# Statistics behind copies in the opening, one transpose as two transfers, and a last sum taken from PSUM: three small edits in an eight-core attention and feed-forward kernel

## Chip, cores and metric

The kernel runs on one Trainium2 chip, on 8 cores at once. Each core computes one of the eight sequences of the batch and the cores exchange nothing. The metric is the time of one execution on the device in microseconds, which is that of the slowest core.

## What is computed

Each core takes x of 2048 tokens by 1024 features. It applies a layernorm, a single-head causal attention in which the normalised x is itself the query, a residual sum, a second layernorm and a feed-forward block that widens to 16384 features:

```python
# layer 0, per sequence
kv = ln(x) @ W.T                      # K, V
scores = ln(x) @ K.T + causal mask
a = ln(x) + softmax(scores) @ V
x = x + a
n = ln(x)                             # second layernorm
z = rails(n)                          # 64 small blocks of 16 x 16, then 16 x 64, for 4 heads
x = x + gelu(z) @ w_cproj.T           # 16384 -> 1024
```

## The kernel before

Everything is written by hand, engine by engine, with semaphores. An engine works through its own list in the order written; a wait in front of an instruction holds all that is behind it in that list. Nothing is reordered.

The tokens are cut into 16 tiles of 128. `x_t` holds all tiles in f32 in SBUF and is updated in place.

**Opening.** SyncE (`sync_program`) loads the x tiles, the first four at once; tiles 4, 5 and 6 wait until chunks 1, 4 and 6 of the value weights `wv_bf` have landed, and 7 to 15 follow freely. GpSimd's queue loads the eight chunks of `wv_bf` first. It loads the eight chunks of the key weights `wk_bf` one at a time, each behind its own in-place scaling of an x tile, from tile 4 on. For each tile VectorE takes the statistics (`v_norm1`), ScalarE turns them into scale and shift and writes the normalised tile (`a_norm1`, `a_norm1_out`), TensorE transposes it (`t_norm_transpose`), VectorE copies the transpose to SBUF (`v_norm_out`, which TensorE's `t_values` waits for) and TensorE multiplies by `wv_bf`. VectorE and ScalarE share the copies of the values from PSUM (`v_values_out`, `a_values_out`). Tiles 12 to 15 are transposed by DMA instead. After the values come the keys, and with them small products for the feed-forward weights (`t_rail_weights`, line 550), which need two more loads, `abA` and `abB`; GpSimd issues these when the last values are done.

**Attention.** For tile q TensorE computes scores, VectorE the row maximum, ScalarE the exponentials `P`, a DMA transpose issued by SyncE makes `PT`, and TensorE multiplies by the values (`t_prob_values`, line 563). `v_attend` (line 886) adds the result to `x_t`. For the last tile the target of the transpose is `PT_last`, 16 blocks of 128 by 128.

**Feed-forward.** The final product is done by a Strassen-like scheme in 16 units (`u`) of 8 tile pairs (`pi`), seven products per pair, accumulated by VectorE into `x_t` and into a helper sum `U` by 128x512 additions from PSUM (`v_drain`, line 809). Products 1 and 6 share bank 0 of PSUM, 5 and 3 bank 1, 7 and 4 bank 2. The factors T1 and T3 are made by GpSimd, T2 and T4 of the first unit by VectorE (`v_T2`, line 814, waits for the load `whi`), and the factors S3, S1, S2, S4 by VectorE as well (lines 825 to 847). In the last unit `U` is added to three parts of each pair by GpSimd (`g_add_U`, line 296), and the parts are stored.

Of the last pair (`pi` = 127), before:

```python
v_drain(e, pi, 3, 0, U[:, 7, :])      # bank 0 into U
...
e.tensor_tensor(out=x_t[:, 15, 512:1024], in0=x_t[:, 15, 512:1024], in1=U[:, 7, :], ...)
e.wait_ge(g_fin, 22)                  # GpSimd: x_t[7, 512:1024] += U
v_drain(e, pi, 7, 1, x_t[:, 7, 512:1024])
e.wait_ge(g_fin, 23)                  # GpSimd: x_t[15, 0:512] += U
```

Of the kernel before, what the change touches and what calls it, by code (L numbers as in the profile page):

```python
# [10 lines left out]
ALU = mybir.AluOpType  # L11
# [4 lines left out]
NU = 16  # L16
# [5 lines left out]
def build_nc():  # L22
# [90 lines left out]
    d_y = sem("d_y")  # L113
    d_pt = [sem("d_pt0"), sem("d_pt1")]
    d_l1 = [sem("d_l1_%d" % q) for q in range(NT)]
    d_l2 = [sem("d_l2_%d" % q) for q in range(NT)]
# [63 lines left out]
    def sync_program(e):  # L180
        for q in range(NT):
            if 4 <= q <= 6:
                e.wait_ge(d_wv[(1, 4, 6)[q - 4]], 16)
            e.dma_start(out=x_t[:, q, :], in_=x_h[q * 128:(q + 1) * 128, :]).then_inc(d_x[q], 16)  # L184
# [4 lines left out]
        for q in range(NT + 5):  # L189
            if q < NT:  # L190
                e.wait_ge(a_exp, q + 1)
                if q == 15:
                    e.wait_ge(d_pt[1], of_tile(13))
                elif q >= 2:
                    e.wait_ge(p_pv, q - 1)
                e.dma_start_transpose(out=PT_of(q)[:, 0:q + 1, :],
                                      in_=P_of(q)[:, 0:(q + 1) * 128]).then_inc(d_pt[q % 2], 16)
            if q >= 5:
                t = q - 5
                e.wait_ge(g_xl2, t + 1)  # L200
                e.dma_start_transpose(out=xl_fm[:, :, t * 128:(t + 1) * 128],
                                      in_=xl2(t)).then_inc(d_l2[t], 16)
        for tt in range(7):
            e.wait_ge(g_fin, 3 * tt + 1)
            s_store(e, tt + 8, 512, 1024)
            e.wait_ge(g_fin, 3 * tt + 2)
            e.wait_ge(a_out, 8 * (NU - 1) + tt + 1)
            s_store(e, tt, 0, 1024)
            e.wait_ge(g_fin, 3 * tt + 3)
            s_store(e, tt + 8, 0, 512)  # L210
        e.wait_ge(v_u, 1)
        s_store(e, 15, 512, 1024)
        e.wait_ge(a_out, 8 * NU)
        s_store(e, 7, 0, 512)
        e.wait_ge(v_cpe, 48 * NU)
        s_store(e, 7, 512, 1024)
        e.wait_ge(v_cpe, 48 * NU + 1)
        s_store(e, 15, 0, 256)
        e.wait_ge(v_cpe, 48 * NU + 2)
        s_store(e, 15, 256, 512)  # L220
# [7 lines left out]
    def gpsimd_program(e):  # L228
# [15 lines left out]
        for q in range(NT):  # L244
# [3 lines left out]
                            scalar2=nmr[:, q:q + 1], op0=ALU.mult, op1=ALU.add).then_inc(g_t1, 1)  # L248
            if 4 <= q < 4 + NCH:
                c = q - 4  # L250
                e.dma_start(out=wk_bf[:, c, :], in_=wkT_h[c * 128:(c + 1) * 128, :]).then_inc(d_wk, 16)
# [14 lines left out]
        for Bk in range(NB - 4):  # L266
# [12 lines left out]
            if b == 2:  # L279
                e.wait_ge(v_s4, Bk + 2)  # L280
                g_T2(e, u)
                g_T4(e, u)
        for tt in range(7):
            pi = 8 * (NU - 1) + tt
# [5 lines left out]
            g_add_U(e, x_t[:, tt + 8, 0:512], tt)  # L290
        e.wait_ge(v_cpe, 6 * (8 * NU - 1) + 3)
        g_add_U(e, x_t[:, 7, 512:1024], 7)
        g_add_U(e, x_t[:, 15, 0:512], 7)

# [259 lines left out]
    def t_prob_values(e, q):  # L554
# [122 lines left out]
    def t_p4_halves(e, Bk, j):  # L677
        u, pi = Bk // 4, 2 * Bk + j
        e.wait_ge(v_cpe, 6 * pi + 4)
        t_half_product(e, 2, A22(Bk % 2), T4[u % 2], j, 0, False)  # L680
        e.wait_ge(v_cpe, 6 * pi + 5)
        t_half_product(e, 4, A22(Bk % 2), T4[u % 2], j, 256, False)
# [8 lines left out]
    def vector_program(e):  # L691
# [25 lines left out]
        v_norm1(e, 12)  # L717
        v_norm1(e, 13)
        v_norm_out(e, 9, 1)
        v_values_out(e, 7)  # L720
        v_norm1(e, 14)
        v_norm_out(e, 10, 0)
        v_values_out(e, 8)
        v_norm1(e, 15)
        v_norm_out(e, 11, 1)
        for q in range(9, NT):
# [18 lines left out]
        for Bk in range(NB):  # L745
            for j in range(2):
# [36 lines left out]
                if pi == 0:  # L783
                    e.wait_ge(v_x2, NT)
                    v_stats(e, NT - 1, v_bn2, v_aggr2)
        pi = 8 * NU - 1
        v_drain(e, pi, 1, 0, x_t[:, 7, 0:512])
        v_drain(e, pi, 2, 1, x_t[:, 15, 512:1024])
        v_drain(e, pi, 3, 0, U[:, 7, :])
        e.wait_ge(v_cpe, 6 * pi + 2)  # L790
        v_drain_half(e, pi, 4, 2, x_t[:, 15, 512:768])
        v_drain_half(e, pi, 5, 4, x_t[:, 15, 768:1024])
        e.wait_ge(v_cpe, 6 * pi + 5)
        e.tensor_tensor(out=x_t[:, 15, 512:1024], in0=x_t[:, 15, 512:1024], in1=U[:, 7, :],
                        op=ALU.add).then_inc(v_u, 1)
        e.wait_ge(g_fin, 22)
        v_drain(e, pi, 7, 1, x_t[:, 7, 512:1024])
        e.wait_ge(g_fin, 23)
        v_drain_half(e, pi, 8, 2, x_t[:, 15, 0:256])
        v_drain_half(e, pi, 9, 4, x_t[:, 15, 256:512])  # L800

    def v_drain_half(e, pi, n, bk, acc):
# [87 lines left out]
    def scalar_program(e):  # L890
        e.wait_ge(g_const, 1)
        a_table(e, AF.Ln, 0)
        for q in range(10):
# [7 lines left out]
            if 7 <= q < 10:  # L901
                a_values_out(e, q - 3)
        for q in range(10, NT, 2):
            a_norm1(e, q, q + 2)
            a_norm1_out(e, q)
            a_norm1_out(e, q + 1)
        for j in range(NCH):
# [165 lines left out]
```

## Time and profile before

| | us |
|---|---|
| median of 3 runs | 1092.78 (1091.28 to 1092.97) |
| the profiled execution, its own time | 1091.78 |
| span of its slowest core (core 1) | 1090.2 |
| TensorE busy in that span | 1075.9 (99%) |
| VectorE, ScalarE, GpSimd busy | 784.8, 474.1, 438.7 |

The time of an execution is that of the whole launch; the span is from the first to the last instruction of one core. Here they differ by 1.6 us. The even cores have spans of 1087.2 to 1088.1 us, the odd ones of 1089.3 to 1090.2. The granted TensorE clock is 1.000 on every core, the level of 2.4 GHz. Rows below give a start and a duration in microseconds from the core's own first instruction.

### The profile page before, as it was taken

What the parts mean: (1) busy time and instruction counts of PE and PEld (TensorE: products, weight loads), DVE (VectorE), ACT (ScalarE), POOL (GpSimd) and SP (SyncE); (2) the same over time, 40 slices, a digit from 0 to 9 for tenths busy, and PEclk for the clock granted to TensorE, in tenths of its full rate; (3) what the DMA queues carried; (4) which work ended last, traced back from release to release, by engine and by line L of the source; (5) the groups of instructions that cost most, each with busy time, mean ns of one, the idle gap of its engine ahead of it and who ended that gap; (6) DMA issues with size and microseconds to landing.
All of it is one profiled execution on the core that took longest, in us unless ns stands there. A gap on an engine that the chain in (4) does not pass through costs nothing.

```text
span 1090.2 us, 17780 instructions; the slowest of 8 cores (1087.2 to 1090.2 us)
## 1 busy us (share of the span) xinstructions
PE 1075.9 (99%) x5456; PEld 473.7 (43%) x5456; DVE 784.8 (72%) x1212; ACT 474.1 (43%) x605; POOL 438.7 (40%) x461
## 2 busy tenths in 40 slices
PE   7999999999999999999999999999999999999998
PEld 5444444443444444444444444444444444444443
DVE  3740355448887788878787778787778778888787
ACT  4814332245444444444444444444444444444442
POOL 3520011234636261626262635343443526161655
PEclk9999999999999999999999999999999999999999
DMA  9934044383540505040504132231405050405034
GB/s 192 251 64 74 13 58 69 64 126 61 87 78 1 78 1 78 1 78 1 78 9 70 24 55 38 41 52 27 73 6 78 1 78 1 78 1 78 2 124 185
DMA packets 66200, 67.47 MB, mean 62 GB/s; under 512 B 42048, under 2 KB 42304, under 8 KB 65856
## 3 DMA queue, kind: packets, MB, share of 16 engines
q0 software_dynamic: 21024, 39.86, 23.7%
q1 hardware_dynamic: 45088, 26.48, 10.1%
q8 instruction: 50, 0.82, 0.3%
q14 instruction: 38, 0.31, 0.1%
HBM read 88.08 MB, written 8.39 MB: 88 GB/s over the span
## 4 chain that ended last, share of the span: by engine, by line
PE 92%; DMA 5%; DVE 1%; issue 1%; POOL 0%; SPq 0%; POOLq 0%; DVEq 0%; ACT 0%; ACTq 0%
PE PS L595 71%; PE PS L537 5%; PE PS L496 5%; PE PS L563 4%; PE PS L587 4%; PE PS L480 2%; DMA wv_bf<-wvT 2%; DMA x_t<-x 2%; DMA PT_last<-P_hi 1%; SPq L184 0%; DVE x_t L809 0%; POOL wv_bf L238 0%; DVE negmax L877 0%; DVE bnst L854 0%; DVE bnst L855 0%
## 5 line engine op out<-in xcount | busy, mean ns | idle before, releaser
L809 DVE TENSOR_TENSOR x_t<-PS,x_t 128x512 f32<-128x512 f32 x638 | 437.2, 686 | 164.5 <-PE PS L595 162.0
L1033 ACT ACTIVATE h<-PS 128x2048 bf16<-128x2048 f32 x128 | 240.3, 1878 | 191.5 <-PE PS L587 191.5
L595 PE MATMUL PS<-T,h 128*128 128x512 bf16 x1020 | 262.4, 380 | 0.0
L321 POOL TENSOR_TENSOR T<-wlo 128x512 bf16<-128x512 bf16 x64 | 72.3, 1158 | 292.0 <-DVE S L847 284.3
L321 POOL TENSOR_TENSOR T<-whi,T 128x512 bf16<-128x512 bf16 x120 | 138.8, 1187 | 54.8 <-DVE S L847 52.6
L989 ACT COPY x_t<-PS 128x512 f32<-128x512 f32 x128 | 74.8, 584 | 185.5 <-PE PS L595 185.5
L595 PEld LDWEIGHTS PS<-T,h 128*128 128x128 bf16 x1020 | 94.7, 98 | 119.8 <-issue 14.2
L595 PE MATMUL PS<-whi,S 128*128 128x512 bf16 x512 | 131.3, 379 | 1.0 <-DVE x_t L809 0.9
L595 PE MATMUL PS<-whi,h 128*128 128x512 bf16 x512 | 132.0, 380 | 0.1
L595 PE MATMUL PS<-T,S 128*128 128x512 bf16 x512 | 131.4, 379 | 0.3 <-DVE x_t L809 0.2
L595 PE MATMUL PS<-wlo,h 128*128 128x512 bf16 x512 | 131.4, 379 | 0.0
L595 PE MATMUL PS<-wlo,S 128*128 128x512 bf16 x508 | 130.4, 379 | 0.0
L985 ACT COPY PS<-x_t 128x512 f32<-128x512 f32 x128 | 75.9, 593 | 81.3 <-DVE x_t L809 81.3
L809 DVE TENSOR_TENSOR U<-PS,U 128x512 f32<-128x512 f32 x120 | 81.4, 679 | 0.6 <-PE PS L595 0.6
L321 POOL TENSOR_TENSOR wlo<-whi,wlo 128x512 bf16<-128x512 bf16 x64 | 78.9, 1261 | 5.1 <-DMA whi<-wcT 3.0
L595 PEld LDWEIGHTS PS<-T,S 128*128 128x128 bf16 x512 | 49.9, 98 | 61.4 <-issue 1.7
L595 PEld LDWEIGHTS PS<-whi,S 128*128 128x128 bf16 x512 | 48.5, 97 | 64.5 <-issue 12.2
L595 PEld LDWEIGHTS PS<-wlo,h 128*128 128x128 bf16 x512 | 50.1, 98 | 60.4
L595 PEld LDWEIGHTS PS<-wlo,S 128*128 128x128 bf16 x508 | 49.6, 98 | 59.9 <-issue 0.2
L595 PEld LDWEIGHTS PS<-whi,h 128*128 128x128 bf16 x512 | 45.0, 98 | 59.8 <-issue 14.2
L304 POOL TENSOR_SCALAR xlroll<-x_t,rstd,nmr 128x1024 bf16<-128x1024 f32 x14 | 17.2, 1226 | 131.5 <-ACT nmr L1025 131.5
L310 POOL DMA_DIRECT2D wlo<-wcT x64 | 34.8, 560 | 66.8 <-PE PS L595 64.4
(88 smaller groups left out, 971.7 us busy)
## 6 DMA issues: line engine op xcount, KB each, us to landing
wlo<-wcT POOLq DMA_DIRECT2D x64, 256.0 KB, 7.4
whi<-wcT POOLq DMA_DIRECT2D x64, 256.0 KB, 11.2
x_t<-x SPq DMA_DIRECT2D x16, 512.0 KB, 10.2
y<-x_t SPq DMA_DIRECT2D x17, 256.0 KB, 2.1
y<-x_t SPq DMA_DIRECT2D x7, 512.0 KB, 2.7
wv_bf<-wvT POOLq DMA_DIRECT2D x8, 256.0 KB, 15.9
wk_bf<-wkT POOLq DMA_DIRECT2D x8, 256.0 KB, 8.8
abA<-abp POOLq DMA_DIRECT2D x1, 1024.0 KB, 10.5
```

Source lines behind the costliest of these rows:

```text
L310: e.dma_start(out=wlo[u % 2][:, i, :], in_=wc_h[zc * 128:(zc + 1) * 128, :]).then_inc(d_wlo[u % 2], 16)
L321: i = e.tensor_tensor(out=out[:, z, :], in0=a[:, z, :], in1=b[:, z, :], op=ALU.subtract)
L480: i = e.matmul(PS[:, po + eh * 512: po + eh * 512 + 512], xl_fm[:, c, qt * 128:(qt + 1) * 128], wv_bf[:, c, eh * 512:(eh + 1) * 512], star ...
L496: i = e.matmul(bank(bk + kbb), wk_bf[:, c, j * 128:(j + 1) * 128], xl_fm[:, c, t0:t0 + 512], start=(c == 0), stop=(c == NCH - 1))
L537: return e.matmul(PS[:, po:po + wdt], xl_fm[:, c, q * 128:(q + 1) * 128], kf[:, c, kb * 512:kb * 512 + wdt], start=(c == 0), stop=(c == NC ...
L563: i = e.matmul(bank(4 + 2 * (q % 2) + eh), PT_of(q)[:, kt, :], vt[:, kt, eh * 512:(eh + 1) * 512], start=(kt == 0), stop=(kt == q))
L587: i = e.matmul(bank(bk + zi).rearrange("p (s t) -> p s t", s=2), railw[r0:r0 + 32, cc, hh, :], rows[r0:r0 + 32], start=True, stop=True)
L595: i = e.matmul(bank(bk), A[:, z, j * 128:(j + 1) * 128], B[:, z, :], start=(first and z == 0), stop=(z == 3), skip_group_check=True)
L809: e.tensor_tensor(out=acc, in0=bank(bk), in1=acc, op=ALU.add).then_inc(v_cpe, 1)
L985: e.copy(out=bank(3), in_=x_t[:, pi % 8, 0:512]).then_inc(a_pre, 1)
L989: e.copy(out=x_t[:, pi % 8, 0:512], in_=bank(3)).then_inc(a_out, 1)
L1033: e.activation(out=h[Bk % 2][:, R % 2, :, :, :].rearrange("p z s t -> p z (s t)"), in_=bank(bk, 4).rearrange("p (z k) -> p z k", k=512), f ...
```

## The change

It makes three groups of edits.

1. *Opening.* On VectorE the copies `v_norm_out` 9 and `v_values_out` 7 go ahead of the statistics of tile 13, and likewise for tiles 14 and 15. ScalarE handles tiles 12 to 15 singly. The key weight chunks are issued behind tiles 7 to 14 instead of 4 to 11. The load of x tile 5 waits for chunk 5 of the value weights instead of chunk 4.
2. *Last probabilities.* `PT_last` is filled by two DMA transposes of 8 blocks each, with a semaphore of its own (`d_last`) for the second, for which TensorE waits in front of its 17th product.
3. *Last pair.* GpSimd adds the `U` of tile pair 7 as it stands after unit 14 at the start of the last unit. The last contribution, bank 0 after product 6, is added by VectorE straight from PSUM to the three parts (`v_drain_U`), and not written to `U`.

```diff
@@ sync_program @@
             if 4 <= q <= 6:
-                e.wait_ge(d_wv[(1, 4, 6)[q - 4]], 16)
+                e.wait_ge(d_wv[(1, 5, 6)[q - 4]], 16)
...
+                if q < 15:
+                    e.dma_start_transpose(out=PT_of(q)[:, 0:q + 1, :],
+                                          in_=P_of(q)[:, 0:(q + 1) * 128]).then_inc(d_pt[q % 2], 16)
+                else:
+                    e.dma_start_transpose(out=PT_last[:, 0:8, :], in_=P_of(15)[:, 0:1024]).then_inc(d_pt[1], 16)
+                    e.dma_start_transpose(out=PT_last[:, 8:16, :], in_=P_of(15)[:, 1024:2048]).then_inc(d_last, 16)
...
-        e.wait_ge(v_u, 1)
+        e.wait_ge(v_cpe, 48 * NU - 2)
         s_store(e, 15, 512, 1024)
@@ gpsimd_program @@
-            if 4 <= q < 4 + NCH:
-                c = q - 4
+            if 7 <= q < 7 + NCH:
+                c = q - 7
...
+        e.wait_ge(v_cpe, 48 * (NU - 1))
+        g_add_U(e, x_t[:, 15, 512:1024], 7)
+        g_add_U(e, x_t[:, 7, 512:1024], 7)
+        g_add_U(e, x_t[:, 15, 0:512], 7)
         for tt in range(7):
...
-        e.wait_ge(v_cpe, 6 * (8 * NU - 1) + 3)
-        g_add_U(e, x_t[:, 7, 512:1024], 7)
-        g_add_U(e, x_t[:, 15, 0:512], 7)
@@ t_prob_values @@
         for kt in range(q + 1):
+            if q == 15 and kt == 8:
+                e.wait_ge(d_last, 16)
@@ t_p4_halves @@
+        e.wait_ge(v_cpe, 6 * pi + 3)
+        t_half_product(e, 2, A22(Bk % 2), T4[u % 2], j, 0, False)
         e.wait_ge(v_cpe, 6 * pi + 4)
-        t_half_product(e, 2, A22(Bk % 2), T4[u % 2], j, 0, False)
-        e.wait_ge(v_cpe, 6 * pi + 5)
         t_half_product(e, 4, A22(Bk % 2), T4[u % 2], j, 256, False)
@@ vector_program @@
         v_norm1(e, 12)
-        v_norm1(e, 13)
         v_norm_out(e, 9, 1)
         v_values_out(e, 7)
-        v_norm1(e, 14)
+        v_norm1(e, 13)
         v_norm_out(e, 10, 0)
         v_values_out(e, 8)
+        v_norm1(e, 14)
+        v_norm_out(e, 11, 1)
         v_norm1(e, 15)
-        v_norm_out(e, 11, 1)
...
         v_drain(e, pi, 1, 0, x_t[:, 7, 0:512])
+        e.wait_ge(g_fin, 3)
         v_drain(e, pi, 2, 1, x_t[:, 15, 512:1024])
-        v_drain(e, pi, 3, 0, U[:, 7, :])
         e.wait_ge(v_cpe, 6 * pi + 2)
+        v_drain_U(e, pi, x_t[:, 15, 512:1024])
+        e.wait_ge(v_u, 1)
         v_drain_half(e, pi, 4, 2, x_t[:, 15, 512:768])
         v_drain_half(e, pi, 5, 4, x_t[:, 15, 768:1024])
-        e.wait_ge(v_cpe, 6 * pi + 5)
-        e.tensor_tensor(out=x_t[:, 15, 512:1024], in0=x_t[:, 15, 512:1024], in1=U[:, 7, :],
-                        op=ALU.add).then_inc(v_u, 1)
-        e.wait_ge(g_fin, 22)
+        v_drain_U(e, pi, x_t[:, 7, 512:1024])
+        v_drain_U(e, pi, x_t[:, 15, 0:512])
+        e.wait_ge(v_u, 2)
         v_drain(e, pi, 7, 1, x_t[:, 7, 512:1024])
-        e.wait_ge(g_fin, 23)
+        e.wait_ge(v_u, 3)
         v_drain_half(e, pi, 8, 2, x_t[:, 15, 0:256])
...
+    def v_drain_U(e, pi, acc):
+        e.wait_ge(p_cpz, 7 * pi + 3)
+        e.tensor_tensor(out=acc, in0=bank(0), in1=acc, op=ALU.add).then_inc(v_u, 1)
```

VectorE in the opening, from the statistics of tile 13 to the last copies of values. Before (three rows of statistics are one tile; L862 is `v_norm_out`, L868 `v_values_out`); the first three rows are tile 13:

```order
L854 BN_STATS bnst<-x_t 128x6
L855 BN_STATS bnst<-x_t 128x6
L857 BN_AGGR mv<-bnst 128x2
L862 COPY xl_fm<-PS 128x8x128
L868 CAST vt<-PS 128x1024
L854 BN_STATS bnst<-x_t 128x6
L855 BN_STATS bnst<-x_t 128x6
L857 BN_AGGR mv<-bnst 128x2
L862 COPY xl_fm<-PS 128x8x128
L868 CAST vt<-PS 128x1024
```

The same place now (L876 is `v_norm_out`, L882 `v_values_out`); here the statistics of tile 13 are the third to fifth row:

```order
L876 COPY xl_fm<-PS 128x8x128
L882 CAST vt<-PS 128x1024
L868 BN_STATS bnst<-x_t 128x6
L869 BN_STATS bnst<-x_t 128x6
L871 BN_AGGR mv<-bnst 128x2
L876 COPY xl_fm<-PS 128x8x128
L882 CAST vt<-PS 128x1024
L868 BN_STATS bnst<-x_t 128x6
L869 BN_STATS bnst<-x_t 128x6
L871 BN_AGGR mv<-bnst 128x2
```

The copy of tile 9's transpose and the copy of the values of tile 7 moved from behind tile 13's statistics to ahead of them.

VectorE at the end, the last pair. Before, from the second addition into `x_t` on (L804 is a half of 256 columns, L794 the addition of `U`):

```order
L809 TENSOR_TENSOR U<-PS,U 128x512 [waits p_cpz]
L804 TENSOR_TENSOR x_t<-PS,x_t 128x256 [waits v_cpe,p_cpz]
L804 TENSOR_TENSOR x_t<-PS,x_t 128x256 [waits p_cpz]
L794 TENSOR_TENSOR x_t<-x_t,U 128x512 [waits v_cpe]
L809 TENSOR_TENSOR x_t<-PS,x_t 128x512 [waits g_fin,p_cpz]
L804 TENSOR_TENSOR x_t<-PS,x_t 128x256 [waits g_fin,p_cpz]
L804 TENSOR_TENSOR x_t<-PS,x_t 128x256 [waits p_cpz]
```

The same place now (L814 is `v_drain_U`, L818 a half, L823 `v_drain`):

```order
L814 TENSOR_TENSOR x_t<-PS,x_t 128x512 [waits v_cpe,p_cpz]
L818 TENSOR_TENSOR x_t<-PS,x_t 128x256 [waits v_u,p_cpz]
L818 TENSOR_TENSOR x_t<-PS,x_t 128x256 [waits p_cpz]
L814 TENSOR_TENSOR x_t<-PS,x_t 128x512 [waits p_cpz] x2
L823 TENSOR_TENSOR x_t<-PS,x_t 128x512 [waits v_u,p_cpz]
L818 TENSOR_TENSOR x_t<-PS,x_t 128x256 [waits v_u,p_cpz]
L818 TENSOR_TENSOR x_t<-PS,x_t 128x256 [waits p_cpz]
```

VectorE has one instruction more, and the two waits on GpSimd (`g_fin`) near the end have become waits on its own results.

## Rows read from the trace of the kernel before

**Rows 1.** Spans and clocks of the cores.
```profile
core 1: 1090.2 us, clock 1.000
...
core 5: 1089.8 us, clock 1.000
```

**Rows 2.** Timeline, TensorE, core 1, opening: start, us, operation, [idle before <- releaser].
```profile
28.43 2.32 PE L480 MATMUL PS<-wv_bf,xl_fm 128*128 128x512 bf16 x10 [0.83 <-DMA wv_bf<-wvT]
...
52.94 1.89 PE L480 MATMUL PS<-wv_bf,xl_fm 128*128 128x512 bf16 x8 [1.03 <-DVE xl_fm L862]
...
78.00 17.43 PE L496 MATMUL PS<-xl_fm,wk_bf 128*128 128x512 bf16 x80
```

**Rows 3.** Timeline, VectorE, core 1, opening.
```profile
50.50 0.69 DVE L854 BATCH_NORM_STATS2 bnst<-x_t 128x6 f32<-128x512 f32 x1 [1.65 <-DMA x_t<-x]
...
52.01 0.67 DVE L862 COPY xl_fm<-PS 128x1024 bf16<-128x1024 bf16 x1
```

**Rows 4.** SyncE's issues of x tile 5 and of tiles 6 to 9, core 1.
```profile
20.41 0.33 SPq L184 DMA_DIRECT2D x_t<-x  x1
25.61 2.58 SPq L184 DMA_DIRECT2D x_t<-x  x4
```

**Rows 5.** Issue to landing of x tiles 4 and 5: KB, us.
```profile
x_t<-x SPq DMA_DIRECT2D x1, 512.0 KB, 8.7
...
x_t<-x SPq DMA_DIRECT2D x1, 512.0 KB, 8.1
```

**Rows 6.** Timeline, TensorE, core 5.
```profile
20.43 9.45 PE L480 MATMUL PS<-wv_bf,xl_fm 128*128 128x512 bf16 x42
...
31.55 1.89 PE L480 MATMUL PS<-wv_bf,xl_fm 128*128 128x512 bf16 x8 [0.19 <-DVE xl_fm L862]
...
94.39 0.62 PE L550 MATMUL PS<-abB,abA 128*128 128x128 bf16 x8 [0.84 <-DMA abB<-abp]
...
246.95 7.07 PE L563 MATMUL PS<-vt,PT_last 128*128 128x512 bf16 x32 [1.23 <-DMA PT_last<-P_hi]
```

**Rows 7.** Timeline, TensorE, core 1, last tile of the attention.
```profile
247.31 7.07 PE L563 MATMUL PS<-vt,PT_last 128*128 128x512 bf16 x32 [0.72 <-DMA PT_last<-P_hi]
```

**Rows 8.** SyncE's transpose into PT_last, core 1: start and time of issue.
```profile
238.40 5.42 SPq L196 DMA_TRANSPOSE PT_last<-P_hi  x1
```

**Rows 9.** Source line 201, transposes of 8 blocks, core 1: issue ns, landing.
```profile
L201 SPq DMA_TRANSPOSE xl_fm<-xlroll x14: 1217/1271/2288, 146.6 to 252.7; - x14
...
DMA to landing us min/median/max: 3.1/3.3/11.0
```

**Rows 10.** Timeline, VectorE, core 5: x tile 5, then ahead of the feed-forward.
```profile
27.82 0.69 DVE L854 BATCH_NORM_STATS2 bnst<-x_t 128x6 f32<-128x512 f32 x1 [1.73 <-DMA x_t<-x]
...
245.31 1.23 DVE L814 TENSOR_TENSOR T<-whi,T 128x2048 bf16<-128x2048 bf16 x1 [3.59 <-DMA whi<-wcT]
...
254.64 0.69 DVE L847 TENSOR_TENSOR S<-h,S 128x1024 bf16<-128x1024 bf16 x1 [0.17 <-DVE S L838]
255.25 0.68 DVE L809 TENSOR_TENSOR x_t<-PS,x_t 128x512 f32<-128x512 f32 x1
```

**Rows 11.** The same place, VectorE, core 1.
```profile
253.33 0.69 DVE L847 TENSOR_TENSOR S<-h,S 128x1024 bf16<-128x1024 bf16 x1 [0.17 <-DVE S L838]
255.34 0.69 DVE L809 TENSOR_TENSOR x_t<-PS,x_t 128x512 f32<-128x512 f32 x1 [1.32 <-PE PS L595]
```

**Rows 12.** Timeline, VectorE, core 1, the last pair.
```profile
1083.02 0.69 DVE L809 TENSOR_TENSOR U<-PS,U 128x512 f32<-128x512 f32 x1 [0.41 <-PE PS L595]
...
1084.47 1.19 DVE L794 TENSOR_TENSOR x_t<-x_t,U 128x512 f32<-128x512 f32 x1
1085.62 0.69 DVE L809 TENSOR_TENSOR x_t<-PS,x_t 128x512 f32<-128x512 f32 x1
1086.96 0.75 DVE L804 TENSOR_TENSOR x_t<-PS,x_t 128x256 f32<-128x256 f32 x2 [0.66 <-POOL x_t L296]
```

**Rows 13.** TensorE's last two products, core 1.
```profile
1085.35 1.04 PE L686 MATMUL PS<-T,h 128*128 128x256 bf16 x8
```

More of the change, by code:

```diff
@@ L114, in build_nc @@
     d_pt = [sem("d_pt0"), sem("d_pt1")]
+    d_last = sem("d_last")
     d_l1 = [sem("d_l1_%d" % q) for q in range(NT)]
@@ L195, in sync_program @@
                     e.wait_ge(p_pv, q - 1)
-                e.dma_start_transpose(out=PT_of(q)[:, 0:q + 1, :],
-                                      in_=P_of(q)[:, 0:(q + 1) * 128]).then_inc(d_pt[q % 2], 16)
+                if q < 15:
[4 more added lines that the diff above has]
+                    e.dma_start_transpose(out=PT_last[:, 8:16, :], in_=P_of(15)[:, 1024:2048]).then_inc(d_last, 16)
             if q >= 5:
@@ L203, in sync_program @@
         for tt in range(7):
-            e.wait_ge(g_fin, 3 * tt + 1)
+            e.wait_ge(g_fin, 3 * tt + 4)
             s_store(e, tt + 8, 512, 1024)
-            e.wait_ge(g_fin, 3 * tt + 2)
+            e.wait_ge(g_fin, 3 * tt + 5)
             e.wait_ge(a_out, 8 * (NU - 1) + tt + 1)
             s_store(e, tt, 0, 1024)
-            e.wait_ge(g_fin, 3 * tt + 3)
+            e.wait_ge(g_fin, 3 * tt + 6)
             s_store(e, tt + 8, 0, 512)
-        e.wait_ge(v_u, 1)
+        e.wait_ge(v_cpe, 48 * NU - 2)
         s_store(e, 15, 512, 1024)
@@ L214, in sync_program @@
         s_store(e, 7, 0, 512)
+        e.wait_ge(v_cpe, 48 * NU - 1)
+        s_store(e, 7, 512, 1024)
         e.wait_ge(v_cpe, 48 * NU)
-        s_store(e, 7, 512, 1024)
+        s_store(e, 15, 0, 256)
         e.wait_ge(v_cpe, 48 * NU + 1)
-        s_store(e, 15, 0, 256)
-        e.wait_ge(v_cpe, 48 * NU + 2)
         s_store(e, 15, 256, 512)
@@ L902, in scalar_program @@
                 a_values_out(e, q - 3)
-        for q in range(10, NT, 2):
-            a_norm1(e, q, q + 2)
+        a_norm1(e, 10, 12)
+        a_norm1_out(e, 10)
+        a_norm1_out(e, 11)
+        for q in range(12, NT):
+            a_norm1(e, q, q + 1)
             a_norm1_out(e, q)
-            a_norm1_out(e, q + 1)
         for j in range(NCH):
```

## The prediction

> **What bounds the kernel now.** I read the cores first, then TensorE's timeline on two of them, then the engine that each of its pauses names. The median of the runs shown is 1092.78 us and the profiled execution took 1091.78, 1.6 more than the span of core 1. The last core ends the execution, and core 5 is only 0.4 behind core 1 [rows 1]. So a gain that core 1 alone has is worth 0.4 at most, and each term is worked out for both.
>
> TensorE is busy for 99% of the span; what can be won is a few pauses. Core 1 pauses in the opening for 0.83 us for a chunk of value weights and 1.03 for a copy by VectorE [rows 2], and at the last attention tile for 0.72 for the transpose [rows 7]. Core 5 has neither pause of the opening as such: its 42 products take 9.45 [rows 6], against 9.15 at the pace of core 1's keys (17.43 / 80 = 0.218 each) [rows 2], so 0.3 is hidden there, and one of 0.19 is short. But it waits 0.84 for `abB` and 1.23 for the last transpose [rows 6]. After the last product both are in the same situation: VectorE finishes the last pair 1.3 after TensorE.
>
> **Opening.** The 1.03 on core 1: the copy that TensorE wanted started at 52.01, right behind statistics that had themselves waited 1.65 for x tile 13 and began at 50.50 [rows 3]. The three statistics instructions take 1.5. With the copy first nothing holds it, so the pause goes: 1.0 on core 1, nothing on core 5. What comes next in VectorE's list has room: per tile 1.5 of statistics, 0.7 of copy and 1.2 of values make 3.4, against 16 products and a transpose, 3.9, on TensorE. ScalarE's single handling adds two sets of five small instructions, and tile 15 is needed only some 10 us later. Nothing is paid for it.
>
> The key weights, issued three tiles later (about 12 us), have their cover in the values: the last `wk_bf` would be issued near 60 and the keys begin at 78.00 [rows 2]; even a landing of 16 us, which the loads at the start needed, ends before. If that cover were gone, each us late would be a us of pause. The x tiles behind tile 5 get this bandwidth.
>
> The 0.83 for the weights: tile 5 is now released by chunk 5. It was released at 20.41 by chunk 4 and the tiles from 6 on at 25.61 by chunk 6 [rows 4], so chunk 5 lies about halfway, near 23. Chunks 6 and 7 then share the DMA engines with less. But tile 4 is still moving until 24.1 and would be ahead of tile 5 in the same queue in any case, so only the stretch between is freed. Bounds: 0 and all 0.83 on core 1, 0 and 0.3 on core 5. I take about half of each, since one of the two or three transfers in flight leaves for about half the time: 0.4 and 0.2.
>
> Then comes `abB`. Its load is issued when the values are done, so it moves with TensorE and nothing of it is covered better. Core 1 reached it 17.3 after its keys began and did not wait; core 5 waited 0.84 [rows 6]. Core 1 was 1.9 later than core 5 in starting it. If core 1 now loads along with the others, it may get their wait: 0 to 0.84, of which I take 0.5 as a loss, since it moves by 1.4 of the 1.9. Core 5 keeps its 0.84.
>
> **Last probabilities.** One transfer of 16 blocks was issued for 5.42 from 238.40 [rows 8] and let TensorE start at 247.31 [rows 7]. The first half of it should land well before 246.6, where TensorE would be free: an 8-block transpose lands 3.1 to 11.0 after its issue, 3.3 in the middle [rows 9], and by the 8.9 of the whole, half is about 4.5, that is 243. TensorE then has 16 products, 3.5, before it needs the second, at 250.1. If that lands where the whole did, 247.2, it costs nothing; if it takes another 3.3 behind it, 250.5, it costs 0.4. I take 0, nearer to the whole, as the same blocks move. The Trainium skill speaks against the split: in "DMA: Bandwidth & Descriptors", section "Anatomy of one DMA — SWDGE (gpsimd) path", each transfer pays about 2.0 us that does not depend on its size. By that estimate the second half would land near 249.2 and the sum would stay the same; the rows of the 8-block transposes, with 3.1 at the least, agree that a short one isn't cheap. SyncE's next four transposes start later by one issue, 1.3 [rows 9]; the third of them is waited for by S4, which before started straight behind S2 (0.17), so this landing did not hold it [rows 10, 11]; late by 1.3 with no room it would cost up to 1.3, which goes into the upper end.
>
> Whether the earlier start is worth something is VectorE's to say. On core 5 it waited 3.59 for `whi`, began T2 at 245.31, and worked without a pause through T4, the sum of tile 14 and S3, S1, S2 to S4 at 254.64; the first addition of the feed-forward followed at 255.25, at once [rows 10]. Product 6 needs that addition, the sum of tile 15 follows it, and the next rail products need that sum. So on core 5 the start of the feed-forward was bound by the landing of `whi`, and 1.23 less waiting for the transpose gives nothing: the pause moves behind product 7. Core 1 had 1.32 of idle time in the same place [rows 11] and can gain its 0.72. If its `whi` now lands as on core 5, less; `whi` and T2 are 1.3 earlier there relative to the last tile. I take 0.5 for core 1 and 0 for core 5.
>
> **Last pair.** Before, from the addition at 1083.02: halves, the addition of `U` in 1.19 at 1084.47, the next at 1085.62, a wait of 0.66 for GpSimd, and two halves from 1086.96 to 1087.71 [rows 12]. Now: addition from PSUM 1083.02 to 1083.71, a wait on its own result (the gap of 0.17 that the trace shows elsewhere after such a wait, as ahead of S4 in [rows 11]), halves from 1083.88 with 0.74, then three additions one per 0.60 (two in a row in [rows 10] start 0.61 apart) from 1084.54, ended at 1086.43, halves from 1086.34 to 1087.09. TensorE's last products, 1085.35 and 0.43 and 0.86 later [rows 13], are ready by then. That is 1087.71 - 1087.09 = 0.6 on every core, and the last store follows as before. The three additions of GpSimd at the start of the last unit take 3.8 in a stretch with no deadline. The first addition of `U` took 1.19 where those from PSUM take 0.69 [rows 12]. The Trainium skill ("SBUF — State Buffer", section "Who interferes with whom") says that a VectorE instruction with two SBUF inputs contends with a reading GpSimd and one with a single SBUF input does not; by it the three new additions stay at 0.69, and S factors beside GpSimd's early three could be held.
>
> **Sum.** Core 1: 0.4 + 1.0 - 0.5 + 0.5 + 0.6 = 2.0, span 1088.2. Core 5: 0.2 + 0 + 0 + 0.6 = 0.8, span 1089.0. Core 5 becomes the last and the gain is 1090.2 - 1089.0 = 1.2. Against the profiled execution that is 1090.6, against the median 1091.6. I give 1091.1, between the two.
>
> **Rivals.** *All of it counts.* If core 5 gains its 1.23 as well, because `whi` lands earlier when the transpose is in two pieces or the opening moves it, and all 0.3, it gains 2.1, span 1087.7, and core 1 at most 0.83 + 1.03 + 0.72 + 0.6 = 3.2: the gain is 2.5, 1089.3 to 1090.3. Against it is that VectorE has no gap on core 5 [rows 10]. *Only the end counts.* The chunks of value weights land as before and core 5 or another odd core has 0.6 or less: with the gain at 0.2 (0.4 between the cores, 0.6 off) to 0.6, 1091.4 to 1092.4. For it: the DMA engines have the same bytes to move. *Tile 5 is late: slower.* Its load is released about 2.6 later and may take 8.1 to 8.7 [rows 5]. On core 5 its statistics began at 27.82 [rows 10]; the copy that the next values wait for stands behind them in VectorE's list, and TensorE took it at 31.55 [rows 6]. Late by all 2.6 and 0.6, the statistics begin at 31.0, end at 32.6, the copy at 33.3, TensorE goes on at 33.6: 2.0 lost, less 0.6 at the end, so core 5 ends at 1091.2, 1.0 later than the kernel before, 1092.8 to 1093.8. From a tile 5 late by 2.2 on the kernel is slower. Against it: the loads are limited together, and bytes that tile 5 doesn't take at 21 the weights take.
>
> **Chances.** Forecast 0.5; all of it 0.2; only the end 0.22; slower 0.08. A difference of 0.2%, 2.2 us, is about what a measurement of this kernel can tell from none. Only the case of all of it passes it, and a little of the forecast's edge with the spread of 1.7 between runs: faster 0.23; slower 0.06; within 0.71. The range goes from the lower edge of the first rival, 1089.4, over the forecast and the second rival to where the third begins, 1092.8.
>
> **What would show it.** On core 1 no wait of TensorE for `xl_fm` near 52; waits for `wv_bf` of 0.4 or less; on several odd cores the wait for `abB`. No wait for `PT_last`, but on the odd cores VectorE's first addition still at once behind S4 and a pause of TensorE ahead of the first rail products of about 1. At the end 0.7 from TensorE's last product to VectorE's last half, not 1.3. I would be wrong if `whi` landed earlier, if tile 5 held TensorE near 32, or if the second half of the transpose came after 250.

## The result, and the profile after

The changed kernel took 1091.03 us, median of 22 runs, beside 1092.65 for 22 runs of the kernel before: a ratio of 0.9985, 95% interval 0.9979 to 0.9992. Executions in which the cores of one die show a lower clock and take 20 to 200 us longer are left out of that ratio and of the medians from here on, and without them the two are 1091.02 and 1092.28. The forecast was 1091.1 in a range of 1089.4 to 1092.8. The profiled execution took 1090.05 (before: 1091.78). Its last core is another one: core 4, not core 1 or 5 [rows 1].

```profile
core 1: 1087.3 us, clock 1.000
...
core 4: 1088.5 us, clock 1.000
core 5: 1086.3 us, clock 1.000
```

TensorE on core 1, opening and last attention tile (start, us, operation, [idle before <- releaser]), answers to [rows 2, 7]:

```profile
52.86 1.46 PE L486 MATMUL PS<-wv_bf,xl_fm 128*128 128x512 bf16 x6
...
75.75 17.43 PE L502 MATMUL PS<-xl_fm,wk_bf 128*128 128x512 bf16 x80
93.42 0.62 PE L556 MATMUL PS<-abB,abA 128*128 128x128 bf16 x8 [0.23 <-DMA abB<-abp]
...
245.16 7.07 PE L571 MATMUL PS<-vt,PT_last 128*128 128x512 bf16 x32 [0.41 <-DMA PT_last<-P_hi]
```

Both pauses of the opening are gone, and the keys begin 78.00 - 75.75 = 2.25 us earlier. A short wait for `abB` has come; the one for `PT_last` fell from 0.72 to 0.41. VectorE's statistics of x tile 5 on core 1, before and now, then SyncE's issues (compare [rows 4, 8]), and how long each half of the transpose took from issue to landing (source lines 201 and 202, in this order; compare [rows 9]):

```profile
28.57 0.69 DVE L854 BATCH_NORM_STATS2 bnst<-x_t 128x6 f32<-128x512 f32 x1 [2.74 <-DMA x_t<-x]
```
```profile
28.26 0.69 DVE L868 BATCH_NORM_STATS2 bnst<-x_t 128x6 f32<-128x512 f32 x1 [2.54 <-DMA x_t<-x]
```
```profile
22.93 7.68 SPq L185 DMA_DIRECT2D x_t<-x  x10
...
236.55 2.00 SPq L201 DMA_TRANSPOSE PT_last<-P_hi  x1
238.60 3.85 SPq L202 DMA_TRANSPOSE PT_last<-P_hi  x1
```
```profile
DMA to landing us min/median/max: 8.5/8.5/8.5
```
```profile
DMA to landing us min/median/max: 7.3/7.3/7.3
```

So the halves landed at 236.55 + 8.5 = 245.05 and 238.60 + 7.3 = 245.9: 0.85 apart, not 4. On the other cores they land 0.8 to 0.9 apart as well.

TensorE and then VectorE on core 4, the one that ended last, ahead of the feed-forward (compare [rows 6, 10]):

```profile
244.59 7.07 PE L571 MATMUL PS<-vt,PT_last 128*128 128x512 bf16 x32 [0.23 <-DMA PT_last<-P_hi]
...
254.59 1.02 PE L603 MATMUL PS<-T,S 128*128 128x512 bf16 x4 [0.34 <-DVE x_t L823]
256.28 0.40 PE L595 MATMUL PS<-xl_fm,abA 32*128 32x512 bf16 x4 [0.67 <-DVE x_t L900]
```
```profile
243.60 1.23 DVE L828 TENSOR_TENSOR T<-whi,T 128x2048 bf16<-128x2048 bf16 x1 [3.24 <-DMA whi<-wcT]
...
252.94 0.69 DVE L861 TENSOR_TENSOR S<-h,S 128x1024 bf16<-128x1024 bf16 x1 [0.17 <-DVE S L852]
253.54 0.68 DVE L823 TENSOR_TENSOR x_t<-PS,x_t 128x512 f32<-128x512 f32 x1
```

The first addition stands at once behind S4, and TensorE waits 0.34 for it and 0.67 for the sum of tile 15. The chain of this core passes through that load for 10.27 us:

```profile
233.24 10.27 DMA whi<-wcT
```

The last pair on core 1, VectorE and the start of TensorE's last products (compare [rows 12, 13]):

```profile
1079.24 0.69 DVE L823 TENSOR_TENSOR x_t<-PS,x_t 128x512 f32<-128x512 f32 x1 [0.17 <-PE PS L603]
1080.35 0.69 DVE L814 TENSOR_TENSOR x_t<-PS,x_t 128x512 f32<-128x512 f32 x1 [0.42 <-PE PS L603]
1081.57 0.76 DVE L818 TENSOR_TENSOR x_t<-PS,x_t 128x256 f32<-128x256 f32 x2 [0.52 <-PE PS L694]
1082.24 1.28 DVE L814 TENSOR_TENSOR x_t<-PS,x_t 128x512 f32<-128x512 f32 x2
1083.43 0.68 DVE L823 TENSOR_TENSOR x_t<-PS,x_t 128x512 f32<-128x512 f32 x1
1084.03 0.75 DVE L818 TENSOR_TENSOR x_t<-PS,x_t 128x256 f32<-128x256 f32 x2
```
```profile
1082.68 1.04 PE L694 MATMUL PS<-T,h 128*128 128x256 bf16 x8
```

From the start of the last products to the end of VectorE it takes 1084.78 - 1082.68 = 2.10, before 1087.71 - 1085.35 = 2.36. The row names TensorE for the 0.52, but in the kernel before VectorE began the same halves 1.72 ahead of the last products, and here only 1.11 ahead, so the first of them was ready:

```profile
1083.63 0.74 DVE L804 TENSOR_TENSOR x_t<-PS,x_t 128x256 f32<-128x256 f32 x2
```

What has come in between is VectorE's wait on its own addition. The 0.52 is put down to it because TensorE is excluded; no row names it.

### The profile page after: what moved, and what is told of

It is laid out like the page before. It is cut to its first block, busy times and chain, and to the rows that moved or that the text cites. A ratio compares the mean times of both kernels' runs of the same rounds, so it can differ in the third digit from the quotient of the medians.

```text
span 1088.5 us, 17803 instructions; the slowest of 8 cores (1086.3 to 1088.5 us)
## 1 busy us (share of the span) xinstructions
PE 1077.3 (99%) x5456; PEld 474.3 (44%) x5456; DVE 785.6 (72%) x1213; ACT 475.2 (44%) x613; POOL 439.6 (40%) x462
## 4 chain that ended last, share of the span: by engine, by line
PE 93%; DMA 3%; DVE 2%; issue 1%; POOL 0%; DVEq 0%; SPq 0%; POOLq 0%
PE PS L603 71%; PE PS L543 5%; PE PS L486 5%; PE PS L595 4%; PE PS L571 4%; PE PS L502 3%; DMA abB<-abp 1%; DMA whi<-wcT 1%; DMA x_t<-x 1%; DVE x_t L823 0%; PE PS L468 0%; DVE h L845 0%; PE PS L556 0%; DVE bnst L868 0%; DVE bnst L869 0%
## 5 line engine op out<-in xcount | busy, mean ns | idle before, releaser
L823 DVE TENSOR_TENSOR x_t<-PS,x_t 128x512 f32<-128x512 f32 x638 | 437.8, 687 | 162.2 <-PE PS L603 159.7
L823 DVE TENSOR_TENSOR U<-PS,U 128x512 f32<-128x512 f32 x119 | 80.9, 680 | 0.2 <-PE PS L603 0.2
```

Of the source, the lines that this page charges most:

```text
L823: e.tensor_tensor(out=acc, in0=bank(bk), in1=acc, op=ALU.add).then_inc(v_cpe, 1)
```

## The experiments

Ratios are to the kernel before on the same chip, where its own median was 1092.46 to 1092.65, with 95% intervals. These are mostly about 1 us to either side, so versions of the changed kernel that differ by half a microsecond are told apart by their traces, not by their times.

| kernel | median us | ratio | interval |
|---|---|---|---|
| e1 opening alone | 1091.70 | 0.9991 | 0.9981 to 1.0000 |
| e2 split alone | 1092.80 | 0.9999 | 0.9990 to 1.0008 |
| e3 last pair alone | 1092.89 | 1.0002 | 0.9993 to 1.0011 |
| e11 copies alone | 1091.32 | 0.9986 | 0.9976 to 0.9995 |
| after + e4 sum between | 1090.55 | 0.9981 | 0.9971 to 0.9990 |
| after + e5 tile 5 at chunk 4 | 1091.32 | 0.9987 | 0.9978 to 0.9997 |
| after + e6 key weights early | 1090.98 | 0.9994 | 0.9979 to 1.0009 |
| after + e7 `abA`, `abB` in halves | 1090.70 | 0.9983 | 0.9974 to 0.9992 |
| after + e8 `whi` behind the transpose | 1100.93 | 1.0074 | 1.0061 to 1.0087 |
| after + e9 S3 first | 1090.33 | 0.9982 | 0.9973 to 0.9990 |
| e10 = after + e4 + e7 + e9 | 1090.25 | 0.9979 | 0.9970 to 0.9988 |
| e12 = after + e4 + e9 | 1090.31 | 0.9978 | 0.9969 to 0.9987 |

**The three parts, each alone.** The kernel before with one part of the change's diff: the lines of tile 5, key weights and the two orders of statistics and copies (e1), those of `d_last` and the two transposes (e2), those of `v_drain_U`, `g_fin` and the last waits (e3).

> The kernel before with the edits of the opening alone: copies ahead of the statistics of tiles 13 to 15, single handling on ScalarE, key weights three tiles later, tile 5 behind chunk 5. My theory: the waits for value weights and for the copy go on every core (from the transpose of tile 4 to the first key product 46.23 us on all cores), abB is waited for 0.2 to 0.8 on about half of them; gain 0.3 to 1.0 us, ratio 0.9991 to 0.9997. Rival (all of the gain of the change is in the opening): ratio 0.9985. Rival (tile 5 late): a wait of TensorE for xl_fm near 31 of over 0.5, and no gain.

> The kernel before with PT_last in two transfers alone. My theory after seeing the changed kernel's trace: the first half lands only about 0.9 us before the second, since neither makes way until the load whi has landed, so TensorE still waits for PT_last on the cores where whi is late, by 0.9 less than in the kernel before; and where VectorE's chain from whi to the first addition has no gap, even that gives nothing. Gain 0 to 0.5 us, ratio 0.9995 to 1.0002. Rival (the first half lands halfway, 4 us before the second): no wait for PT_last on any core.

> The kernel before with the edits of the last pair alone. My theory: from the start of TensorE's last two half products to the end of VectorE's last half 2.15 us on every core against 2.43 before; a gap of 0.5 between the first addition from bank 0 and the halves, which is a wait on VectorE's own result; gain 0.3 us, ratio 0.9997. Rival (as forecast at first, the gap is 0.17): 1.8 us and a gain of 0.6.

Only the opening alone moved the median clearly, by 0.9, and its interval just reaches 1. With it no core waited for a copy behind tile 4 (the 0.19 near 31 us stands on every core of nearly every run, before and after), but pauses came back later; TensorE on core 3 of e1:

```profile
94.29 0.65 PE L550 MATMUL PS<-abB,abA 128*128 128x128 bf16 x8 [0.91 <-DMA abB<-abp]
...
246.76 7.07 PE L563 MATMUL PS<-vt,PT_last 128*128 128x512 bf16 x32 [1.11 <-DMA PT_last<-P_hi]
```

The split alone left no wait for `PT_last` on any core, and the last pair alone shortened the end by the same 0.26, yet neither shows in the time, and gains of that size could not. In e2 the wait for `PT_last` did not go for the reason named as the rival: the halves land 0.8 apart there too. On the cores whose opening had paused TensorE came later to the last tile, at 247.46 on core 4, and by then the first half had landed. TensorE on core 4 of e2, then on core 4 of e3, each the slowest or within 0.2 us of it:

```profile
53.87 1.89 PE L485 MATMUL PS<-wv_bf,xl_fm 128*128 128x512 bf16 x8 [1.77 <-DVE xl_fm L869]
...
247.46 7.08 PE L570 MATMUL PS<-vt,PT_last 128*128 128x512 bf16 x32
```
```profile
54.70 1.61 PE L481 MATMUL PS<-wv_bf,xl_fm 128*128 128x512 bf16 x5 [2.29 <-DVE xl_fm L869]
```

The wait for the copy in the old opening, 1.03 on core 1 [rows 2], is 1.8 and 2.3 in these two executions: the size of this pause changes from execution to execution.

**Which part of the opening.** e11 is the kernel before with VectorE's copies ahead of statistics alone; e5 and e6 are the changed kernel with one piece taken back:

```
e5:  -  e.wait_ge(d_wv[(1, 5, 6)[q - 4]], 16)
     +  e.wait_ge(d_wv[(1, 4, 6)[q - 4]], 16)
e6:  -  if 7 <= q < 7 + NCH:  c = q - 7
     +  if 4 <= q < 4 + NCH:  c = q - 4
```

> The kernel before with VectorE's new order of copies and statistics alone; key weights, tile 5 and ScalarE as before. Theory (each of the two opening terms is apart: the order removes the wait for a copy, the room for chunk 7 comes from tile 5): waits for xl_fm near 48 to 55 are gone or short, but waits for wv_bf of 0.5 to 1.2 stay on some cores, and x tiles come as late as before, with key weights in their way, so a core whose tile 13 or 14 is over 3 late still waits; time 0.9990 to 1.0 of the kernel before. Rival (the order of VectorE is worth nothing, the later key weights did all of it): waits for xl_fm of 1 or more on several cores as before, and 1.0.

> The changed kernel with the load of x tile 5 behind chunk 4 of the value weights again. If the later load of tile 5 is what made room for chunk 7, the wait for value weights ahead of tile 4's transpose comes back (0.3 to 1.0 us on most cores, from the transpose of tile 3 to that of tile 4 9.8 to 10.5 us against 9.5 to 9.7), and the time rises by 0.3 to 0.8 us where no abB wait takes it up. If the key weights are what made room, nothing changes.

> The changed kernel with the key weights behind tiles 4 to 11 again. Theory: with the copies ahead of the statistics TensorE does not wait for the later arrival of tile 13 (47 to 50 us instead of 42 to 45), so the time stays within 0.3 us. Rival (the order of VectorE alone was not enough): a wait for xl_fm near 52 or 56 of 0.3 us or more on some cores, and 0.3 to 1 us more.

In e11 no core waited for a copy behind tile 4, its interval lies below 1, and its ratio is no worse than that of the whole opening. So the order on VectorE alone covers what the opening gave, as far as these times can tell. The waits for value weights stayed; TensorE on core 1 of e11, and of e5, where five more cores had 0.17 to 1.14:

```profile
27.76 2.32 PE L480 MATMUL PS<-wv_bf,xl_fm 128*128 128x512 bf16 x10 [0.75 <-DMA wv_bf<-wvT]
```
```profile
28.33 2.32 PE L486 MATMUL PS<-wv_bf,xl_fm 128*128 128x512 bf16 x10 [1.25 <-DMA wv_bf<-wvT]
```

So tile 5 made the room for chunk 7. What was won there can be taken up by the next load: on core 7 of the changed kernel TensorE waited 0.60 at 30.04 for ScalarE's copy of values, which stands in its list behind the normalising of tile 4, and tile 4's statistics had waited 3.46 for its load. Four cores of e1 have such a wait, 0.35 to 0.71. Core 6 of e5 shows a wait of 2.61 for an earlier chunk of weights at 17.74 and ended last; that wait was over before tile 5 could be released, so the edit of e5 has no part in it.

In e6 six cores went through; on two the copy was late again, by 0.31 and 1.35. On the second VectorE had waited 2.17 for a tile of x. VectorE, core 6:

```profile
45.82 0.69 DVE L868 BATCH_NORM_STATS2 bnst<-x_t 128x6 f32<-128x512 f32 x1 [2.17 <-DMA x_t<-x]
...
47.34 0.67 DVE L876 COPY xl_fm<-PS 128x1024 bf16<-128x1024 bf16 x1
```

The new order removes most of these waits. That the later key weights remove the rest is not shown: e11 has them early too and no such wait in its one trace. The median of e6 is that of the changed kernel; its ratio and wide interval come from one execution of 1098.73, for which there is no trace.

**The landing of the transpose.** e8 issues the load of `whi` only when the transpose has landed; on GpSimd, ahead of that load:

```
+    e.wait_ge(d_last, 16)
```

> The changed kernel with the load whi of unit 0 issued only after PT_last has landed. A measurement: it takes the load out from under the transposes and puts VectorE's T2 later. Theory: the first half of PT_last then lands 3 to 4 us after its issue instead of 8.5, and the second 1 to 2 us behind it, so TensorE never waits for PT_last; T2 starts at about 250 instead of 242.6 and the first addition with it, so the kernel gets 4 to 7 us slower. Rival (the transposes are slow by themselves, whi has no part in it): the first half still takes about 8 us.

Without that load beside it the first half lands 4.9 us after its issue, not 8.5 (4.6 to 4.9 on the eight cores, against 6.8 to 8.5). The halves are still under 1 us apart, 241.2 and 237.53 + 4.5 = 242.0. Source lines 201 and 202 of core 1:

```profile
L201 SPq DMA_TRANSPOSE PT_last<-P_hi x1: 1217/1217/1217, 236.3 to 236.3; - x1
...
DMA to landing us min/median/max: 4.9/4.9/4.9
```
```profile
L202 SPq DMA_TRANSPOSE PT_last<-P_hi x1: 1428/1428/1428, 237.5 to 237.5; - x1
...
DMA to landing us min/median/max: 4.5/4.5/4.5
```

The wait for `PT_last` is gone, and the kernel is 9.9 us slower than the changed one, where 4 to 7 had been expected: VectorE and TensorE on core 1 stand still for `whi`:

```profile
252.91 1.23 DVE L829 TENSOR_TENSOR T<-whi,T 128x2048 bf16<-128x2048 bf16 x1 [12.45 <-DMA whi<-wcT]
```
```profile
260.70 1.86 PE L604 MATMUL PS<-T,h 128*128 128x512 bf16 x4 [8.36 <-DVE h L846]
```

**The end of the last pair.** e4 puts the second sum of `U` between the first and the wait on it:

```
     v_drain_U(e, pi, x_t[:, 15, 512:1024])
+    v_drain_U(e, pi, x_t[:, 7, 512:1024])
     e.wait_ge(v_u, 1)
```

> The changed kernel with the addition from bank 0 into x_t[7, 512:1024] moved ahead of the wait for VectorE's own first addition, so that the wait has another instruction under it. If the 0.5 gap is the wait on its own result, the gap vanishes and VectorE ends about 0.4 earlier: 1.75 us from the last half products' start to the last half against 2.15. If something of TensorE's (the two half products into banks 2 and 4) holds the halves, they start no earlier than 1.49 us after the first of these products and nothing changes, or the end moves by less than 0.1.

VectorE and the last products, core 1 of e4:

```profile
1082.24 1.29 DVE L814 TENSOR_TENSOR x_t<-PS,x_t 128x512 f32<-128x512 f32 x2 [0.41 <-PE PS L603]
1083.44 0.75 DVE L818 TENSOR_TENSOR x_t<-PS,x_t 128x256 f32<-128x256 f32 x2
...
1085.45 0.74 DVE L818 TENSOR_TENSOR x_t<-PS,x_t 128x256 f32<-128x256 f32 x2
```
```profile
1084.57 1.04 PE L694 MATMUL PS<-T,h 128*128 128x256 bf16 x8
```

The addition fills the gap: the halves begin 1.20 behind the first sum, without it 1.22, and the end is 1086.19 - 1084.57 = 1.62 behind the last products, 0.48 less, on all eight cores.

**`abB`.** e7 loads the first four chunks of both operands, then the other four, and TensorE waits for `d_ab2` ahead of chunk 4:

```
-  e.dma_start(out=abA[:].rearrange("p c h k -> p (c h k)"), in_=abp_h[0:128, :]).then_inc(d_ab, 16)
-  e.dma_start(out=abB[:].rearrange("p c h k -> p (c h k)"), in_=abp_h[128:256, :]).then_inc(d_ab, 16)
+  for s_ab, c0 in ((d_ab, 0), (d_ab2, 4)):
+      for t_ab, r0 in ((abA, 0), (abB, 128)):
+          e.dma_start(out=t_ab[:, c0:c0 + 4].rearrange("p c h k -> p (c h k)"),
+                      in_=abp_h[r0:r0 + 128, c0 * 512:(c0 + 4) * 512]).then_inc(s_ab, 16)
```

> The changed kernel with abA and abB loaded in four transfers, the halves that the first four rail products need first, with a semaphore of their own. Theory: the wait for abB (0.23 to 0.32 us on cores 1, 2, 4 and 6 of the changed kernel's profile, up to 0.84 before) vanishes on all cores, 17.27 us from the first key product to the first rail product everywhere; gain 0.2 to 0.4 us. Rival: what core gains there is taken back at whi, because the slowest core's first addition hangs on whi's landing, which moves along with TensorE, so it is not taken back in full; or the loads are slower in four pieces and the wait stays.

On all eight cores the first rail product followed the keys at 17.26 to 17.27, without a wait; core 1:

```profile
93.03 0.61 PE L561 MATMUL PS<-abB,abA 128*128 128x128 bf16 x8
```

**The chain from `whi`.** e9 moves S3 to where VectorE waits anyway:

```
     if q == NT:
+        v_S3(e, 0)
         v_T2(e)
         v_T4(e)
...
-        v_S3(e, 0)
         v_S1(e, 0)
```

> The changed kernel with VectorE's sum S3 of the first block of rail factors put ahead of T2 and T4, where VectorE waits for whi anyway. Theory (the start of the feed-forward hangs on the landing of whi and on VectorE's chain behind it, without a gap on the cores that wait): the chain from T2 to the first addition gets shorter by S3, about 1.3 us; TensorE's short pauses ahead of products 6 and 8 of the feed-forward (0.34 and 0.67 for x_t) go away, and the span of the cores that have them falls by 0.6 to 1.3, so 0.9990 to 0.9995 of the changed kernel. Rival (the pauses there belong to TensorE's own products or to the transposed probabilities): the wait for PT_last, 0.2 to 0.4, and the pauses ahead of 6 and 8 stay as they are and the time is that of the changed kernel, 0.9985.

VectorE and TensorE on core 5 of e9:

```profile
241.43 0.69 DVE L839 TENSOR_TENSOR S<-h 128x1024 bf16<-128x1024 bf16 x1
243.02 1.22 DVE L828 TENSOR_TENSOR T<-whi,T 128x2048 bf16<-128x2048 bf16 x1 [0.90 <-DMA whi<-wcT]
...
253.59 0.69 DVE L823 TENSOR_TENSOR x_t<-PS,x_t 128x512 f32<-128x512 f32 x1 [1.41 <-PE PS L603]
```
```profile
256.34 0.40 PE L595 MATMUL PS<-xl_fm,abA 32*128 32x512 bf16 x4 [0.27 <-issue]
```

Now VectorE has 1.4 of idle time ahead of the first addition, and on no core does TensorE wait for it or for the sum of tile 15 here; only the 0.2 to 0.5 of an instruction's own start is left.

**The candidates.**

> The changed kernel with three further edits together: the second sum of the last pair between the first and the wait on it (0.48 on every core when alone), abA and abB loaded in halves (no wait for abB when alone, 0.26 to 0.65 on the cores that had one), and S3 ahead of T2 and T4. If the three terms lie on different stretches and add on the core that ends last: 0.5 + 0.3 + 0.6 = 1.4 less than the changed kernel, about 1089.6 or 0.9972 of the kernel before; VectorE's last half 1.68 behind the start of the last products; 17.27 from the first keys to the first rail product on all cores. Rival (DMA landings at the last attention tile take up what the earlier stretches give): only the 0.5 of the end shows, 0.9980.

> The changed kernel with the second sum of the last pair between the first and the wait on it, and S3 ahead of T2 and T4, but abA and abB in two whole loads. It takes the halves of abA and abB out of the candidate. Theory (the halves only move a pause: with them the stretch from the last rail products to the last half products took 827.0 to 828.3 us, against 826.7 to 827.4 in the changed kernel): waits for abB of 0.2 to 0.9 come back on three to five cores, the feed-forward stretch is back at 826.7 to 827.4, the last stretch is 1.68, and the time is within 0.3 us of the candidate, 1090.0 to 1090.6. Rival (the halves are worth their 0.3 to 0.7): 0.5 us more than the candidate, 1090.8 or above.

Both are 0.7 to 0.8 us below the changed kernel's median and both intervals lie below 1; against the changed kernel itself the gain is within the intervals. The three edits add up to 1.4 only on paper, and e9 alone already stood at 1090.33. e10 has no wait for `abB`, e12 has four of 0.28 to 0.54, and they take the same time, so halving `abA` and `abB` bought nothing that these times can show. Part of what was won is paid behind it: TensorE waits for VectorE's sums at 288 to 305 us. This is core 0 of e12, the second slowest:

```profile
294.12 1.02 PE L603 MATMUL PS<-T,h 128*128 128x512 bf16 x4 [0.60 <-DVE x_t L823]
...
303.91 1.02 PE L603 MATMUL PS<-whi,S 128*128 128x512 bf16 x4 [0.56 <-DVE x_t L823]
```

Such waits stand in the kernel before too, 0.5 to 1.1 on seven cores and none on one; on core 4 of the changed kernel they are 0.30 and 0.33. Why a core draws the one or the other sum was not settled. From the last rail products ahead of the feed-forward to the last half products a core took 826.7 to 827.4 us in the changed kernel and 827.0 to 828.3 in e10. In e12 it took 826.9 to 828.2, so the halves are not the only cause of the longer ones, as had been thought. These waits are only part of that, and the rest stays open.

## Why the prediction was right in total, and which of its steps were not

**The total came near, in part by luck.** The sum gave a gain of 1.2 for core 5, and 1091.1 is the middle between what that makes of two references, 1090.6 and 1091.6. Measured were 1091.03, and a gain of 1.6 by the ratio or 1.3 by the medians of the result section. But the terms did not come out as set. On core 1, where the sum said 2.0, the span fell by 2.9, most of it in these pieces: 0.83 + 1.03 - 0.23 + 0.31 at the four pauses, 0.26 at the end, and 0.56 because the stretch of the feed-forward took 826.73 instead of 827.29, for which the sum had no term. That stretch took 826.4 to 827.4 on the eight cores before.

**The core that ends last: wrong.** The forecast named core 5 as the new last core, with its own 0.84 for `abB` and its `whi`. Core 5 had neither pause afterwards and gained 3.5 us, not 0.8; core 4 had them, at 0.26 and 0.34 + 0.67. I had read these pauses as belonging to the odd cores. Over all runs they move from core to core; they are waits for landings of transfers. The mechanism, that some core still waits for `whi` and for `abB` and ends last, was right.

**Copy wait, 1.0 on core 1: right,** and more general than I said. From the transpose of tile 4 to the first key product it took 46.22 or 46.23 us on seven cores and 46.47 on core 6; before, 47.41 on core 1 and 47.00 on core 3. What the wait can cost beyond its own length is in the last section.

**Weights wait, half of 0.83: too little.** It went wholly on core 1. e5 shows that the release of tile 5 did it. I had let the chunks profit for half the time only; chunk 7 needed just this room.

**Tile 5 late, the rival for slower: fell.** Its issue moved by 2.5 us, yet its statistics began at 28.26 on core 1, before at 28.57, and at 27.05 on core 5, before at 27.82 [rows 10]. On core 6 they did come late, at 29.35 instead of 27.75, and TensorE's wait for the copy behind them was 0.30 instead of 0.19.

**Key weights for nothing: right as a cost.** No core waited for them. Whether their later issue gains anything stays open (e6, e11).

**`abB` comes to core 1: right, half as large.** 0.23 instead of 0.5, and 0.23 to 0.32 on four cores, where before it was 0.24 to 0.84 on three. With the copies alone (e11) it was 0.58 to 0.84 on five, so part of the opening's gain is given back there.

**First half of the transpose at 243, halfway: wrong.** This was the step that failed outright. I took half the bytes for half the time. The halves land 0.85 apart, and how late both land depends on the load of `whi`: 8.5 us with it, 4.9 without (e8). So three cores still waited 0.18 to 0.41 for `PT_last`. The second half landed only 0.85 behind the first. The Trainium skill's 2.0 us that do not depend on size ("DMA: Bandwidth & Descriptors", section "Anatomy of one DMA — SWDGE (gpsimd) path"), stated there for transfers that GpSimd issues and set by me behind the landing of the whole, are not paid one after the other by these two transfers of SyncE.

**No gain on the core that waits for `whi`: right.** Core 4 shows the forecast row for row: first addition at once behind S4, a pause ahead of the first rail products. e9 shows it from the other side: with 1.3 us taken out of VectorE's chain both waits were gone on all cores, and so they were in e10 and e12.

**Last pair, 0.6: the term was mis-sized, 0.26 measured.** The order of instructions and each duration (0.69, 0.60 apart, 0.75) came as forecast. The gap behind VectorE's wait on its own addition is 1081.57 - 1081.04 = 0.53, and I had set 0.17. The 0.17 of [rows 11] is such a wait in another place; why this one is 0.36 longer the runs do not show. (The 0.17 of the row at 1079.24 above is a wait for TensorE.) e3 has the gap as well, 0.54. e4 shows that the gap is free time for VectorE, as the sum that fills it costs nothing and 0.48 comes back.

**The new additions at 0.69: right, but GpSimd was not beside them.** They took 0.69 and 1.28 for two, where the old one took 1.19 [rows 12]; GpSimd's last addition on core 1 ended at 1079.62, before the first of them. The kernel before has a row for the case that was meant: its addition from PSUM at 1085.62 took 0.69 [rows 12] while GpSimd was busy from 1083.85 to 1086.79. GpSimd's three early additions took 1.3 each, and S3 beside them 0.68, so they held nothing there. Whether GpSimd is why the old addition took 1.19 no run shows.

## What to carry to other kernels

On eight cores a pause that comes from a transfer's landing belongs to no core: read it on all of them, and value an edit by what it does to the core that happens to have the most of them, not to the core that had it in one profile. Two transposes issued one behind the other finished nearly together; to get data early, look at what else is moving (here the `whi` load), or shorten the work behind the landing, which removed the waits on every core. Two pauses of TensorE in the opening, of 2.3 and 2.6 us, were followed by a slow clock (below), so taking out a pause can be worth more than its length. Put an independent instruction between a result and the wait on it.

## What was not expected of the hardware

After TensorE had been idle for 8.4 us in e8, its next products took 1.86 to 1.91 per four instead of 1.03 until 266. The stretches show why; columns are the length, busy time and number of TensorE, its weight loads, VectorE, ScalarE and GpSimd, then the granted clock, the DMA share and GB/s:

```profile
251.00:260.00 9.00, 1.34 (x7) 0.39 (x4) 6.78 (x6) 0.00 (x0) 6.98 (x5) 0.80 0.25 38
260.00:266.00 6.00, 5.30 (x16) 1.70 (x16) 5.45 (x8) 0.59 (x1) 1.51 (x1) 0.50 0.22 44
266.00:275.00 9.00, 8.99 (x45) 3.61 (x46) 8.56 (x16) 5.99 (x5) 0.00 (x0) 0.97 0.00 0
```

The granted clock fell to 0.50, the level of 1.2 GHz, behind the idle stretch and stayed there for the first 12 products. Groups of four then start 1.7 apart instead of 0.86, about 2.5 us for the three. That belongs in the sum of e8: 8.4 of pause and 2.5 of slow clock, less the 1.0 that such a core lost there in the changed kernel (core 4), make 9.9, and the medians differ by 1100.93 - 1091.02 = 9.9.

A shorter pause did the same in the old opening. On core 4 of e3 TensorE waited 0.94 and then 2.29 for copies, the second ahead of 54.70; the granted clock behind it:

```profile
50.00:54.00 4.00, 2.42 (x18) 1.13 (x15) 2.09 (x6) 1.17 (x3) 3.44 (x4) 1.00 1.08 257
55.50:58.50 3.00, 3.00 (x15) 1.62 (x13) 1.48 (x4) 1.98 (x2) 1.90 (x2) 0.50 1.07 161
```

From 59 on it was 1.00 again. From the transpose of tile 4 to the first key product this core took 51.45 instead of 46.23: 3.23 of pauses and 2.0 more. Core 6 of e5 had a clock of 0.50 from 17.5 to 20.5, behind its wait of 2.61. In e2 core 4 paused 0.83 and 1.77 in the same place, and its clock stayed at 1.00.

This bears on what the change is worth. A mean clock of 0.998 over 1090 us stands, by my estimate, for some 4 us at 0.50, and 4 us at half the clock cost about 2 us. Of the 95 executions of the kernel before that were measured beside the experiments, 18 took over 1093.3 us, and in 14 of these the core that ended last had a mean clock of 0.998. Of the 21 executions of the changed kernel none took as long; of 108 of all versions with the copies ahead of the statistics (without e8) one did, the 1098.73 of e6, while e2 and e3, with the old order, have 6 in 21. So the new order of VectorE seems to remove not only the pause but also a slow stretch that sometimes follows it. That the copy's wait is the cause in all these executions is not shown, as only one of them, in e3, has a trace.
